# Graph layer over a 5120 x 5120 adjacency: two half-block sums accumulated together, centring by a second matmul, and finer alternation of the two products

**Trace summary.** One profiled execution on the slowest core, in us unless ns is written; L12 is line 12 of the kernel. 1 busy time (PEld: TensorE's weight loads), 2 busy tenths in 40 slices (PEclk: granted clock), 3 DMA queues, 4 the chain that ended last, 5 costly groups with the idle time before them and its releaser, 6 DMA issues.

```text
span 412.5 us, 15127 instructions
## 1 busy us (share of the span) xinstructions
PE 389.0 (94%) x7046; PEld 260.3 (63%) x7046; DVE 265.5 (64%) x258; ACT 107.8 (26%) x267; POOL 92.3 (22%) x105
## 2 busy tenths in 40 slices
PE   7969999979999999999999999999999999999981
PEld 6856766555666656665666666556566656666771
DVE  2996750591376484948558493946749483999555
ACT  2112220701340161143016113401611340153232
POOL 0310030203058303204030411403041130303232
PEclk9998999998999999999999999999999999999975
DMA  8999999999267959795886979598697969000003
GB/s 251 348 349 362 385 386 386 386 384 387 104 224 289 310 207 378 246 388 195 327 305 214 377 244 387 174 349 287 229 331 252 390 227 336 2 4 5 2 27 102
DMA packets 61300, 108.63 MB, mean 263 GB/s; under 512 B 2219, under 2 KB 15148, under 8 KB 61238
## 3 DMA queue, kind: packets, MB, share of 16 engines
q1 hardware_dynamic: 60784, 107.49, 73.2%
q10 hardware_dynamic: 454, 0.19, 0.2%
HBM read 106.35 MB, written 1.31 MB: 261 GB/s over the span
## 4 chain that ended last, share of the span: by engine, by line
PE 82%; DVE 10%; issue 2%; ACT 2%; DMA 1%; POOL 0%; ACTq 0%; DVEq 0%
PE psum L638 40%; PE psum L677 39%; DVE turned L489 5%; ACT y_rep L371 2%; PE psum L691 2%; PE psum L699 1%; DMA ring<-in_weights_dram 1%; DVE e_all L467 1%; DVE stat L471 1%; DVE ring L462 1%; DVE stat L520 0%; DVE h_sums L574 0%; POOL h_sums L313 0%; DVE x_all L563 0%; DVE y_rep L554 0%
## 5 line engine op out<-in xcount | busy, mean ns | idle before, releaser
L489 DVE STREAM_TRANSPOSE turned<-ring 128x1280 f32<-128x1280 f32 x136 | 192.6, 1477 | 63.2 <-PE psum L677 63.1
L638 PE MATMUL psum<-ring,e_all 128*64 128x256 f32 (+1 forms) x1760 | 180.0, 363 | 1.4 <-POOL e_all L288 0.6
L677 PE MATMUL psum<-turned,y_rep 32*64 32x320 f32 x4352 | 160.3, 434 | 8.1 <-issue 4.7
L638 PEld LDWEIGHTS psum<-ring,e_all 128*64 128x64 f32 x1760 | 120.6, 138 | 61.7 <-issue 12.5
L677 PEld LDWEIGHTS psum<-turned,y_rep 32*64 32x64 f32 x4352 | 99.3, 133 | 65.2 <-issue 16.8
L313 POOL TENSOR_TENSOR h_sums<-h_new,h_sums 128x320 f32<-128x320 f32 x76 | 63.6, 870 | 280.6 <-ACT h_new L384 280.6
L371 ACT COPY y_rep<-y_own 32x256 f32<-32x256 f32 (+1 forms) x160 | 62.7, 392 | 94.8 <-DVE y_own L499 92.9
L384 ACT COPY h_new<-psum 128x320 f32<-128x320 f32 x76 | 30.5, 428 | 166.8 <-PE psum L677 146.7
L499 DVE STREAM_TRANSPOSE y_own<-psum 128x256 f32<-128x256 f32 (+1 forms) x11 | 4.6, 418 | 61.3 <-PE psum L638 61.3
L489 DVE STREAM_TRANSPOSE ring<-ring 128x1280 f32<-128x1280 f32 x24 | 33.7, 1473 | 0.3
L677 PE MATMUL psum<-ring,y_rep 32*64 32x320 f32 x768 | 26.6, 429 | 0.0
(11 more groups left out here) (52 smaller groups left out, 77.4 us busy)
## 6 DMA issues: line engine op xcount, KB each, us to landing
ring<-in_adj_dram SPq DMA_DIRECT2D x90, 1024.0 KB, 11.3
ring<-in_adj_dram SPq DMA_DIRECT2D x20, 512.0 KB, 9.2
x_all<-in_x_dram SPq DMA_DIRECT2D x5, 256.0 KB, 6.1
out_dram<-x_all SPq DMA_DIRECT2D x2, 384.0 KB, 2.5
out_dram<-x_all SPq DMA_DIRECT2D x2, 256.0 KB, 2.4
ring<-in_constants_dram ACTq DMA_DIRECT2D x1, 96.0 KB, 3.2
ring<-in_weights_dram ACTq DMA_DIRECT2D x2, 32.0 KB, 4.4
ring<-in_diags_dram ACTq DMA_DIRECT2D x1, 20.0 KB
```

Of the source, the lines that this page charges most:

```text
L489: nc.vector.transpose(slot(n).rearrange("p (m t i) -> p t m i", i=Q, m=GA), of.rearrange("p t (m j) -> p t m j", j=Q)).then_inc(t_ready, 1)
L638: mm = pe.matmul(y_ps(b)[D * c:D * (c + 1), 0:cols], e_all[:, t * D:(t + 1) * D], panels(b)[:, t, cols * c:cols * (c + 1)], start=(t == 0) ...
L677: mm = pe.matmul(h_ps(b, chunk)[g][D * h:D * (h + 1), 0:PW], y_rep[b % 2][rows, m * D:(m + 1) * D], by_half[rows, i, h], start=(m == 0), s ...
```

**Timings so far.**

| | before |
|---|---|
| median of 3 runs | 414.15 us |
| profiled execution, time / span | 414.31 / 412.5 us |
| busy: PE, PEld, DVE, ACT, POOL | 389.0, 260.3, 265.5, 107.8, 92.3 us |
| DMA | 108.63 MB, mean 263 GB/s |
| one batch of the embedding on VectorE, lines 462, 467, 471, 473 | 0.70, 1.05, 0.70, 0.04 us |
| granted clock, PE busy: 15 to 30 us | 1.00, 12.14 of 15.00 us |
| 30 to 50 us | 0.91, 18.59 of 20.00 us |
| 50 to 100 us | 0.97, 47.47 of 50.00 us |
| 100 to 345 us | 1.00, 242.32 of 245.00 us |
| 395 us to the end | 0.55, 7.83 of 17.50 us |

**Reference program.**

```python
x = 5120 x 64, adj = 5120 x 5120, all float32
u = par_u[0] * par_u[1] * (diag_u[:, None] * x[:2048] @ W_u) + x[:2048]
i = par_i[0] * par_i[1] * (diag_i[:, None] * x[2048:] @ W_i) + x[2048:]
e = concatenate([u, i])
h = adj @ (adj.T @ e)
mu, var = mean(h, -1), var(h, -1)
o = (h - mu) * rsqrt(var + 1e-5) * ln_gamma + ln_beta + x
out = layernorm(x + o)          # over the 64 features, no gain
```

**Change tried.** It has five parts. The embedding is centred on the weights' side: W loses the mean of its columns on VectorE, and a second matmul with a centring matrix `c2` gives the centred x, so VectorE has two operations a batch and GpSimd none. The runs of `product` and `multiply` alternate four times a block instead of twice, in runs of 4 slots and 2 or 3 loads. The products of the last two blocks are in a new order: block 9's first chunk, then slots 8 to 11 of block 9, block 10's first chunk, slots 12 to 15 of block 9, block 10's second chunk; the second chunks of both are accumulated in the same PSUM banks, and block 9's is not moved on its own. The norm's groups 0 and 1 are taken up one after the other within the last chunk, with all additions of c on VectorE. Seven spare matmuls, whose result nobody reads, run behind the last product. The diff, without some of its lines:

```diff
+    LATE = [(PREV, 8, 12), (LAST, 0, 8), (PREV, 12, 16), (LAST, 8, 16)]
...
+        xc_ps = [bank[5], bank[7]]
...
+        def number(b, k):
+            if b < PREV or k < SA[PREV] and b == PREV:
+                return FIRST[b] + k
+            n = FREE
+            for of, k0, k1 in LATE:
+                if of == b and k0 <= k < k1:
+                    return n + k - k0
+                n += k1 - k0
-            if n >= FREE:
-                at = HALF[PREV] * NT * W + (n - FREE) % RSLOTS * SLOT
+            late = n - FREE
+            if 0 <= late < 8 or 12 <= late < 16:
+                at = HALF[PREV] * NT * W + late % 12 * SLOT
+                return ring[:, at:at + SLOT]
+            if late >= 16:
+                at = HALF[LAST] * NT * W + (late - 16) * SLOT
...
+        def moved(b, chunk):
+            return 8 * (b - 1) + 4 * chunk if b < LAST else 8 * (PREV - 1) + 4
...
-                if b + 1 < NB:
+                if b < PREV:
...
             def move_sums(b, chunk):
-                act.wait_ge(t_used, FIRST[b] + SA[b] * (chunk + 1))
+                act.wait_ge(t_used, number(b, SA[b] * (chunk + 1) - 1) + 1)
...
             copy_y(1)
             for b in range(1, NB):
                 move_sums(b, 0)
-                if b + 1 < NB:
+                if b < LAST:
                     copy_y(b + 1)
+                if b < PREV:
                     move_sums(b, 1)
-                    act.wait_ge(t_used, FIRST[LAST])
+                    act.wait_ge(t_used, FREE + 16)
-                    act.wait_ge(h_added, 8 * LAST - 4)
+                    act.wait_ge(h_added, moved(LAST, 0) + 4)
...
+        def w_block(h):
+            return w2[h * D:(h + 1) * D, :].rearrange("p (g c) -> p g c", g=2)[:, :, h * D:(h + 1) * D]
...
+            nc.gpsimd.memset(c2, 0.0).then_inc(c2_zeroed, 1)
+            pool.wait_ge(c2_zeroed, 1)
+            pool.wait_ge(const_in, 16)
+            for h in range(2):
+                at = slice(h * D, (h + 1) * D)
+                nc.gpsimd.tensor_copy(c2[at, at], fold_sb[at, :]).then_inc(c2_ready, 1)
...
+            dve.wait_ge(w_in, 32)
+            for h in range(2):
+                at = slice(h * D, (h + 1) * D)
+                nc.vector.tensor_reduce(w_mean[at, :], w_block(h), AXIS.X, ALU.add).then_inc(w_summed, 1)
+            dve.wait_ge(w_summed, 2)
+            nc.vector.tensor_scalar(w_mean, w_mean, -1.0 / D, None, ALU.mult).then_inc(w_meant, 1)
+            dve.wait_ge(w_meant, 1)
+            for h in range(2):
+                mean = w_mean[h * D:(h + 1) * D, :].rearrange("p (g d) -> p g d", d=1).to_broadcast([D, 2, D])
+                nc.vector.tensor_tensor(w_block(h), w_block(h), mean, ALU.add).then_inc(w_ready, 1)
+            dve.wait_ge(diag_t, 1)
-            dve.wait_ge(diag_t, 1)
...
-                nc.vector.tensor_tensor(by_panel(e_tmp[k % 2]), by_panel(xw_ps[k % 2][:, :]),
+                e_k = e_all[:, k * BATCH * D:(k + 1) * BATCH * D]
+                nc.vector.tensor_tensor(by_panel(e_k), by_panel(xw_ps[k % 2][:, :]),
-                dve.wait_ge(x_in[k], 16)
-                e_k = e_all[:, k * BATCH * D:(k + 1) * BATCH * D]
-                nc.vector.tensor_tensor(e_k, e_tmp[k % 2], x_batch(k), ALU.add).then_inc(e_added, 1)
-                dve.wait_ge(e_added, k + 1)
-                if k >= 2:
-                    dve.wait_ge(e_ready, k - 1)
-                nc.vector.tensor_reduce(e_sum[k % 2], by_panel(e_k), AXIS.X, ALU.add).then_inc(e_reduced, 1)
-                dve.wait_ge(e_reduced, k + 1)
-                nc.vector.tensor_scalar(e_sum[k % 2], e_sum[k % 2], -1.0 / D, None, ALU.mult).then_inc(e_summed, 1)
+                nc.vector.tensor_tensor(e_k, e_k, xc_ps[k % 2][:, :], ALU.add).then_inc(e_ready, 1)
-                n = FIRST[b] + k
+                n = number(b, k)
-                if n >= FREE + RSLOTS:
-                    dve.wait_ge(t_used, n - RSLOTS + 1)
+                if n >= FREE + 16:
+                    dve.wait_ge(t_ready, FREE + 12)
+                elif n >= FREE + 12:
+                    dve.wait_ge(t_used, n - 12 + 1)
+                elif n >= FREE + 8:
+                    dve.wait_ge(t_used, FREE)
-                    dve.wait_ge(t_ready, FREE if n < FREE + SA[PREV] else FIRST[LAST])
+                    dve.wait_ge(t_ready, FREE)
...
-            for b in range(3, LAST):
+            for b in range(4, LAST):
-            y_after[FIRST[LAST] + 1] = LAST
+            y_after[FREE + 8] = LAST
+            y_after[FIRST[3]] = 3
-                for k in range(2 * SA[b]):
-                    if FIRST[b] + k in y_after:
-                        turn_y(y_after[FIRST[b] + k])
+                for k in range(2 * SA[b] if b < PREV else SA[b] if b == PREV else 0):
+                    if number(b, k) in y_after:
+                        turn_y(y_after[number(b, k)])
-                    if 3 <= b < 3 + NBATCH and k == SA[b] + R:
+                    if 3 <= b < 3 + NBATCH and k == SA[b] + 4:
+            for b, k0, k1 in LATE:
+                for k in range(k0, k1):
+                    if number(b, k) in y_after:
+                        turn_y(y_after[number(b, k)])
+                    turn(b, k)
...
+            add_c(0)
+            add_c(1)
+            reduce_z(0)
+            invert_z(0)
+            reduce_z(1)
+            invert_z(1)
...
-                    pe.wait_ge(e_scaled, k - 1)
+                    pe.wait_ge(e_ready, k - 1)
+                if k == 1:
+                    pe.wait_ge(scale_ready, 2)
-                    mm = pe.matmul(xw_ps[k % 2][:, j * P:(j + 1) * P], xt_sb[k % 2][:, j * P:(j + 1) * P],
-                                   w2[:, g * P:(g + 1) * P], start=True, stop=True)
+                    at = slice(j * P, (j + 1) * P)
+                    pe.matmul(xw_ps[k % 2][:, at], xt_sb[k % 2][:, at], w2[:, g * P:(g + 1) * P], start=True, stop=True)
+                    mm = pe.matmul(xc_ps[k % 2][:, at], xt_sb[k % 2][:, at], c2, start=True, stop=True)
...
-                                           by_half[rows, i, h], start=(m == 0), stop=(m == WIDTH[b] // Q - 1))
+                                           by_half[rows, i, h], start=(m == 0 and (b, chunk) != (LAST, 1)),
+                                           stop=(m == WIDTH[b] // Q - 1 and (b, chunk) != (PREV, 1)))
...
             pe.wait_ge(const_in, 16)
             turn_x(0)
-            turn_x(1)
-            pe.wait_ge(w_in, 32)
-            pe.wait_ge(w_zeroed, 1)
-            embed(0)
             spread_vec()
             turn_diag()
+            turn_x(1)
+            pe.wait_ge(w_ready, 2)
+            pe.wait_ge(w_zeroed, 1)
+            pe.wait_ge(c2_ready, 2)
+            embed(0)
+            embed(1)
             turn_x(2)
-            embed(1)
+            behind(0, 0)
+            embed(2)
             turn_x(3)
-            embed(2)
+            behind(0, 1)
+            embed(3)
             turn_x(4)
-            embed(3)
-            behind(0, 0, 1)
+            behind(0, 2, 3)
             embed(4)
-            behind(0, 2, 3, 4, 5, 6, 7, 8, 9)
+            behind(0, 4, 5, 6, 7, 8, 9)
             behind(1, 0, 1)
-            chunk(0, 0)
+            product(0, 0, 4)
             behind(1, 2, 3, 4)
-            chunk(0, 1)
+            product(0, 4, 8)
             behind(1, 5, 6, 7, 8, 9)
             behind(2, 0, 1)
-            chunk(1, 0)
+            product(1, 0, 4)
             behind(2, 2, 3, 4, 5, 6, 7, 8, 9)
-            chunk(1, 1)
-            behind(3, 0, 1)
-            for b in range(2, NB):
-                chunk(b, 0)
-                if b + 1 < NB:
-                    behind(b + 1, *range(2 if b == 2 else 5, 10))
-                chunk(b, 1)
-                if b + 2 < NB:
-                    behind(b + 2, 0, 1, 2, 3, 4)
+            product(1, 4, 8)
+            product(2, 0, 4)
+            behind(3, 0, 1, 2)
+            product(2, 4, 8)
+            behind(3, 3, 4, 5, 6)
+            product(2, 8, 12)
+            behind(3, 7, 8, 9)
+            product(2, 12, 16)
+            behind(4, 0, 1, 2, 3, 4)
+            for b in range(3, LAST):
+                product(b, 0, 4)
+                behind(b + 1, 5, 6)
+                product(b, 4, 8)
+                behind(b + 1, 7, 8, 9)
+                if b < PREV:
+                    product(b, 8, 12)
+                    behind(b + 2, 0, 1)
+                    product(b, 12, 16)
+                    behind(b + 2, 2, 3, 4)
+            product(PREV, 8, 12)
+            product(LAST, 0, 8)
+            product(PREV, 12, 16)
+            product(LAST, 8, 10)
+            turn_h(0)
+            sum_squares(0)
+            product(LAST, 10, 11)
+            turn_h(1)
+            sum_squares(1)
+            product(LAST, 11, 16)
+            pe.wait_ge(sd_ready, 2)
+            for i in range(7):
+                mm = pe.matmul(spare_ps, e_all[:, 0:P], e_all[:, P:2 * P], start=True, stop=True)
+            mm.then_inc(warmed, 1)
```

(65 more changed lines are left out.)

**Outcome.** Run time went up by 0.84%.

The changed kernel took 416.42 us (median of 12 runs, 414.54 to 417.97) against 413.56 us for the kernel before in the same runs: ratio 1.0084, 95% interval 1.0055 to 1.0114. It is 0.8% slower. Its profiled span is 415.2 us against 412.5.

What follows compares the result with a forecast made beforehand. TensorE was taken to bound the kernel from first product to last sums. Sum: 414.15 + 2 + 2.5 - 3 + 1 - 2.5 = 414.2 us, range 408.5 to 419; faster by over 1% 0.27, within 1% 0.50, slower 0.23.

Steps and rivals of the forecast that it cites:

- the start: Embedding at the kernel's start: 40 more TensorE records, about 5 us, first product near 34 us instead of 31.09; net +2 us.
- block 2: Block 2's first products wait for banks without two loads' multiplies to cover it, while a later stall goes; net +2.5 us.
- the tail's term: After the last product: spare matmuls keep TensorE awake, at most 3.5 us, but VectorE and ScalarE then bind; -2.5 us.
- its way to a slower kernel: Strongest way to slower: the stall ahead of block 2 also drops the clock and the start gives nothing back; 419 us.
- The steady blocks: Products 3 to 8: runs of four slots remove 7.8 us of transpose waits, splits cost 4.4 us; net -3 us.
- The last two blocks' second chunks in one: Blocks 9 and 10: the sum that is no longer moved was taken to be off the path, with no gain counted.
- a further split and a wait: End of the kernel: one more split and a wait for the last y copies; +1 us.

**Why the prediction held in its total, and where its terms did not.**

The kernel became 0.8% slower (416.4 us against 413.6 in the same runs), because what the change loses at the start and in block 2 is more than what the finer alternation wins. The forecast was 414.2 us, the same as before, most likely within 1%, in a range of 408.5 to 419 us. Both held, but the start was priced too low by about as much as the kernel became slower. That the tail's term came out at its size is luck as far as is known, since its reason was not borne out.

- **The start was mis-sized: this is the main cause of the measured loss.** The forecast counted +2 us for centring the embedding by a second matmul, which is 40 more records on TensorE. With the old embedding put back alone the kernel took 410.7 us, a ratio of 0.9966 to the kernel before instead of 1.0084: the new one costs 4.9 us. The forecast had the last embedding end near 24 us and the first product start near 34; in the profile they are 27.4 and 36.5 us. What failed is that the added records were priced at the higher clock. TensorE idled for 2.7 us while the constants landed, and then took 0.43 instead of 0.22 us for each of the first ten pairs of records. With seven more warm-up matmuls over that gap the last embedding ended at 24.6 us and the first product came at 33.7 us, as forecast, and the time was 2.3 us lower (412.8 us, ratio 1.0029), so by the times the clock is nearly half of the loss. The granted clock was 0.77 in the first 15 us, against 1.00 with the longer warm-up. The split is not clean: with the old embedding put back TensorE also idled, for 2.3 us, and its clock was 0.50 from 9 to 15 us, and the old embedding with the longer warm-up was not tried. The Trainium skill, "TensorE: Matmul & The Clock Gate", "Part 1: The HAM clock gate (the 'warmup' mystery)", says that the engine's throttled state is the default and that activity releases it. The warm-up rows agree: the first 16 records took 3.69 us, 0.23 us each, and with the longer warm-up 14 more added only 1.87 us, 0.13 us each. The granted clock of the profile does not show this; it stands at 1.00 there. The order of the loads by itself is no cause: with the constants first again the time was 415.9 us, a ratio of 1.0079.
- **Block 2 went as forecast in sum, though larger in its parts.** The forecast gave +2.5 us for products that no longer have two loads' work in front of them; the two profiles differ there by 2.4 us. The six profiles that kept this part of the change took 1.0 to 2.6 us longer there than the one of before. The wait also halved TensorE's clock: four slots took 8.06 us instead of 4.49. The forecast kept that only as its way to a slower kernel. It was hidden in the sum because the kernel before lost time there as well, which the forecast did not count in full: a stall of 1.90 us that also dropped the clock, so that the multiplies behind it took 15.45 us instead of 13.99. The finer runs took that stall away. So with the two loads put back in front, the time fell by 5.0 us (410.3 us, ratio 0.9963), to below the kernel before: the stage took 50.9 us, against 57.0 in the changed kernel and 54.7 before.
- **The steady blocks were forecast well.** The forecast was -3 us: 7.8 us of waits for transposes removed, up to 4.4 us of switches added. Blocks 3 to 8 took 215.7 us instead of 218.8. With the coarse runs put back the time rose by 3.8 us (418.8 us, ratio 1.0176), and the waits for VectorE were back in the chain. A run of 4 slots costs 4.49 us, two of them 0.18 more than one run of 8, as supposed; splitting five loads' multiplies into two and three costs 0.15 (3.60 and 5.33 us, against 8.78).
- **The tail's size was right in the profile, its reason was not borne out.** The forecast gave -2.5 us to the spare matmuls; the profile had -3.0 us, with the norm's first group at 1.60 instead of 2.07 us, at the higher clock. But without the spare matmuls the time was the same (415.3 us, ratio 1.0091), and the clock stayed up over 1.85 us of idleness, where in the kernel before it had fallen behind 1.84 us. The whole difference lies in the norm's matmuls: from the first group's start to the last one's end it was 7.85 us before and 4.63 without the spare matmuls, and from there to the end of the span 8.9 and 9.1 us. The same section of the Trainium skill says that the number of slow matmuls differs from run to run, as the clock's monitor is not tied to the kernel's start; these two cases fit that, but do not prove it. All seven profiles of the changed kernel and its variants have the fast tail, but there is only one profile of the kernel before. Whether the 3 us are the change's or that execution's stays open. The measured parts, +4.9 and -3.8 us by the times and +2.4 by the profiles, make +3.5 of a total of 2.9 us. The times among them are uncertain by 1.6 and 2.5 us, so the rest neither shows a gain in the tail nor excludes one.
- **The last two blocks' second chunks in one** were called off the path. Their stage lost only 0.3 us between the start of block 9's products and the end of the last product, where +1 was forecast for a further split and a wait; it was not tried alone.

**What to carry to other kernels.**

When a stage moves work to TensorE, price it at the clock that the stage in front leaves: here idle stretches of 1.8 to 3.3 us were followed, in some executions, by records at nearly twice their time, for up to some 7 us. When runs of two products are reordered, ask for each run what was covering its wait; the same two loads were worth 5 us in front of a wait and nothing behind it. Runs as short as the buffer between producer and consumer (four slots here) kept both engines going, and cost 0.2 us a split.

**What the runs showed of the hardware that was not expected.**

- The same idleness of TensorE, 1.84 and 1.85 us, let the granted clock fall to 0.50 in one kernel and left it at 1.00 in another, with TensorE busy for the 2 us in front in both. It is so at the start too: behind 1.97 us of idleness the changed kernel's first product took 4.57 us, and behind 1.98 us in the run with the constants first it took 6.26 us. A matmul that is put in to keep the clock up has to be judged by the time, not by one trace.
- The start scatters. With the same loads and the same work of TensorE at the start, the weights landed at 7.03 us in one execution and 8.28 us in another, and y of block 2 was done at 71.78 and 74.82 us. The four profiles of the changed kernel and of variants with its start unchanged have the first product at 34.87, 36.52, 36.68 and 37.89 us.
- The granted clock of a profile can miss a slow stretch at the start. In the run without spare matmuls it is 1.00 throughout the first 30 us, but the pairs of embedding records came 0.43 us apart up to 16.3 us and 0.22 us after. The spacing of equal records is the surer sign.
- The kernel before is not equally fast in all executions: of 25 runs the four fastest took 408.7 to 409.2 us at a mean granted clock of 0.985 to 0.989, the four slowest 414.2 to 414.5 us at 0.972 to 0.973.
